# The last chunk's hand-over, the order of the last dense tiles and the final sums in a recommendation kernel

**Trace summary.** How to read it: one execution, slowest core, us unless ns; L and a number is a source line. 1 busy time by engine, 2 the same in 40 slices (tenths; PEclk the granted TensorE clock), 3 DMA queues, 4 the chain that set the end, 5 groups by cost and what they waited for, 6 DMA issues and landing times.

```text
span 2767.2 us, 66658 instructions
## 1 busy us (share of the span) xinstructions
PE 2654.6 (96%) x17928; PEld 2645.3 (96%) x17928; DVE 2275.8 (82%) x4580; ACT 1825.3 (66%) x4774; POOL 2250.2 (81%) x1912
## 2 busy tenths in 40 slices
PE   0699999999999999999999999999999999999998
PEld 0599999999999999999999999999999999999997
DVE  2688888888888888888888888888888888888874
ACT  1366666666666667666666766676676666667653
POOL 5788888888888888888888888888888888877753
PEclk9799999999999999999999999999999999999999
DMA  9754554545444454544545454444545445453431
GB/s 163 168 135 113 134 133 119 138 111 143 123 130 126 117 149 112 136 118 126 140 117 138 112 142 124 125 131 117 149 113 135 119 126 141 117 137 112 135 107 28
DMA packets 199913, 349.82 MB, mean 126 GB/s; under 512 B 66631, under 2 KB 118696, under 8 KB 199614
## 3 DMA queue, kind: packets, MB, share of 16 engines
q1 hardware_dynamic: 181758, 339.69, 44.9%
q0 software_dynamic: 10496, 2.88, 2.9%
q10 hardware_dynamic: 7488, 5.80, 0.7%
HBM read 344.29 MB, written 14.17 MB: 130 GB/s over the span
## 4 chain that ended last, share of the span: by engine, by line
PE 94%; SPq 2%; DMA 2%; DVE 1%; issue 1%; POOL 0%; ACT 0%; POOLq 0%; ACTq 0%; DVEq 0%
PE acc L618 61%; PE acc L619 28%; PE acc L642 2%; PE hrep L653 1%; DMA lin<-w 1%; SPq L312 1%; DMA odd<-lin 0%; DVE W L991 0%; PE hrep L719 0%; SPq L302 0%; SPq L317 0%; PE acc L697 0%; PE acc L698 0%; PE acc L699 0%; PE hrep L721 0%
## 5 line engine op out<-in xcount | busy, mean ns | idle before, releaser
L618 PE MATMUL acc<-W,xhi_d 128*128 128x400 f32 x5632 | 1734.0, 367 | 13.7 <-DVE xlo_d L1016 12.4
L619 PE MATMUL acc<-W,xlo_d 128*128 128x200 f32 x5632 | 1436.5, 255 | 0.0
L1016 DVE TENSOR_TENSOR xlo_d<-prod_d,xhi_d 128x512 fp32r<-128x512 f32 (+1 forms) x1536 | 983.2, 640 | 206.7 <-ACT xhi_d L772 202.6
L1008 DVE TENSOR_TENSOR prod_d<-hrep,xrep 128x512 f32<-128x512 f32 (+1 forms) x1536 | 1038.7, 677 | 109.2 <-ACT hrep L808 38.3
L539 POOL TENSOR_TENSOR xlo_p<-prod_p,xhi_p 128x512 fp32r<-128x512 f32 (+1 forms) x768 | 955.1, 1244 | 171.1 <-ACT xhi_p L766 122.7
L619 PEld LDWEIGHTS acc<-W,xlo_d 128*128 128x128 f32 x5632 | 1080.7, 192 | 0.0
L618 PEld LDWEIGHTS acc<-W,xhi_d 128*128 128x128 f32 x5632 | 1061.7, 189 | 15.3 <-DVE xlo_d L1016 13.6
L772 ACT ACTIVATE xhi_d<-prod_d 128x512 fp32r<-128x512 f32 (+1 forms) x1536 | 886.4, 578 | 229.3 <-PE acc L619 220.7
L618 PE MATMUL acc<-W,xhi_p 128*128 128x400 f32 x2944 | 917.2, 363 | 9.5 <-POOL xlo_p L539 9.5
L533 POOL TENSOR_TENSOR prod_p<-hrep_s,xrep 128x512 f32<-128x512 f32 x512 | 668.1, 1305 | 168.7 <-ACT hrep_s L803 121.4
L619 PE MATMUL acc<-W,xlo_p 128*128 128x200 f32 x2944 | 751.9, 255 | 0.0
(11 more groups left out here) (90 smaller groups left out, 925.0 us busy)
## 6 DMA issues: line engine op xcount, KB each, us to landing
xrep<-xs SPq DMA_DIRECT2D x384, 384.0 KB, 3.6
l0x<-xs SPq DMA_DIRECT2D x378, 136.5 KB
xrep<-xs SPq DMA_DIRECT2D x384, 128.0 KB, 3.9
xrep<-xs SPq DMA_DIRECT2D x128, 336.0 KB
xrep<-xs SPq DMA_DIRECT2D x128, 64.0 KB
l0x<-xs SPq DMA_DIRECT2D x378, 19.5 KB
raw<-table,idx POOLq DMA_INDIRECT x328
W<-lin SPq DMA_DIRECT2D x2, 2100.0 KB
```

What stands on the lines that cost most here:

```text
L618: pe.matmul(bank[:, 0:2 * OUTS], hi, w, start=first, stop=last, skip_group_check=True)
L619: return pe.matmul(bank[:, 0:OUTS], lo, w[:, 0:OUTS], start=False, stop=last, skip_group_check=True)
L1008: nc.vector.tensor_tensor(to, h, xrep[:, (par + layer - 1) % 2, a:a + count, :], ALU.mult).then_inc(s_prod_d, 1)
L1016: op = nc.vector.tensor_tensor(xlo_d[:, slot, 0:split], bank[:, 0:split], xhi_d[:, slot, 0:split].bitcast(F32), ALU.subtract)
```

**Starting point.**

- time, median of 3: 2768.95 us (2767.6 to 2770.64)
- profiled execution: 2769.01 us, span 2767.2 us
- busy share: TensorE, DVE, POOL, ACT: 96%, 82%, 81%, 66%
- chain that ended last, TensorE's share: 94%
- last tile of step 127 on TensorE starts: 2695.15 us
- first and last tile of step 128 start: 2700.82 and 2711.17 us
- turns of dense tiles 5, 6 and 7 start: 2745.18, 2750.85 and 2753.88 us
- DVE begins the last dense dot: 2762.53 us

**Reference program.**

```python
inputs = emb[feature_ids] * feature_vals[:, :, None]          # [1024, 39, 16]
h, finals = inputs, []
for i in range(3):
    x = jnp.einsum('bhd,bmd->bhmd', h, inputs).reshape(B, -1, 16)
    x = relu(jnp.einsum('bcd,oc->bod', x, Ws[i]) + bs[i][None, :, None])
    if i != 2: h, direct = x[:, :100], x[:, 100:]
    else:      direct = x
    finals.append(direct)
cin_result = jnp.sum(jnp.concatenate(finals, axis=1), axis=-1)
d = relu(inputs.reshape(B, -1) @ dnn_W0.T + dnn_b0)
d = relu(d @ dnn_W1.T + dnn_b1)
out = (jnp.concatenate((cin_result, d), axis=1) @ fc_W.T + fc_b)[:, 0]
return out + jnp.sum(input_biases, axis=1)
```

**Modification.** In step 127 the last h of layer 1 is taken, turned and spread inside the step, after groups D8 and D9, and is written where layer 0's spread h lay. Step 128 therefore reads that place; its first P product and its first two D products are issued from step 127 like those of any other step. Layer 2's last sum goes to the PSUM bank of layer 0, and the evacuation of layer 2's sum for chunk 126 moves behind step 128's group D6. The dense tiles use the other two banks. For the last dense tile TensorE turns tile 6 before the second product of tile 5, not after it. The sums over chunks and features are issued ahead of the last dense dot.

```diff
+        def bank_of(layer, c):
+            return acc[0] if layer == 2 and isinstance(c, int) and c == LAST else acc[layer]
+        def spread_of(i, layer):
+            return (0, CHUNKS + 1) if isinstance(i, int) and i == CHUNKS else (layer - 1, i + 2 - layer)
...
 # POOL
             for i in range(2 + DIM * (TILES - 1), CHUNKS):
-                step(i, i % 2, p_groups(i + 1)[0] if i < LAST else None)
-            product(CHUNKS, 0, p_groups(CHUNKS)[0])
+                step(i, i % 2, p_groups(i + 1)[0])
             step(CHUNKS, 0, None)
 # TensorE
+            def turn_last():
+                pe.wait_ge(s_hbuf[1], CHUNKS)
+                pe.wait_ge(s_prod_d, d_num(LAST, 5) + 1)
+                pe.transpose(hrep[0][:, 0, :], hbuf[1][:], ident[:]).then_inc(s_turn[0], 1)
...
                     multiply(i, kind, g)
+                    if (kind, g) == ("D", 8) and layers == (1, 2):
+                        turn_last()
-                    if (kind, g) == ("D", 10) and 1 in layers:
+                    if (kind, g) == ("D", 10) and 1 in layers and 0 in layers:
                         turn(1, i, i)
...
             def dense_first(tile):
-                bank, s = acc[tile % 2], tile % 3
+                bank, s = acc[1 + tile % 2], tile % 3
...
+                if tile == TILES - 1:
+                    dense_turn(tile - 1)
                 if tile >= 2:
                     dense_second(tile - 2)
-                if tile >= 1:
+                if 1 <= tile < TILES - 1:
                     dense_turn(tile - 1)
 # ACT
-                if layers == (2,):
-                    spread(1, i - 1, i - 1)
-                    high(i, "P", p_groups[0])
-                    low_copy(2, i - 2, i - 1)
...
-                    elif 1 in layers and 2 in present(i + 1) and present(i + 1) != (2,):
-                        high(i + 1, kind, 0 if 0 in present(i + 1) else 2)
+                    elif 1 in layers and 2 in present(i + 1):
+                        high(i + 1, kind, p_groups_of(i + 1)[0])
...
+                    if (kind, g) == ("D", 8) and layers == (1, 2):
+                        take(1, i)
+                    if (kind, g) == ("D", 9) and layers == (1, 2):
+                        spread(1, i, i)
+                    if (kind, g) == ("D", 6) and layers == (2,):
+                        low_copy(2, i - 2, i - 1)
 # DVE
+                    if d == 8 and layers == (1, 2):
+                        evacuate(1, i)
+                    if d == 6 and layers == (2,):
+                        evacuate(2, i - 2)
...
-                step(i, i % 2, d_groups(i + 1)[0:2] if i < LAST else [])
-            evacuate(2, LAST - 1)
-            product(CHUNKS, 0, d_groups(CHUNKS)[0])
-            product(CHUNKS, 0, d_groups(CHUNKS)[1])
+                step(i, i % 2, d_groups(i + 1)[0:2])
             step(CHUNKS, 0, [])
...
             dense_dot(TILES - 2)
-            dense_dot(TILES - 1)
             for layer in range(3):
                 dve.wait_ge(s_dot[layer], CHUNKS)
... (the sums over chunks and features)
             dve.wait_ge(s_fin, 5)
+            dense_dot(TILES - 1)
             dve.wait_ge(s_ddot, TILES)
```

More of the change, by code:

```diff
@@ L523, in product @@
                 elif k == 4:
-                    pool.wait_ge(s_hrep[1], i * 2 - 1)
+                    l, count = spread_of(i, 2)
+                    pool.wait_ge(s_hrep[l], count * 2 - 1)
                 if some(n - 2):
@@ L531, in product @@
                 else:
-                    one, many = hrep_s[layer - 1][:], xrep[:, (par + layer - 1) % 2, a:a + count, :]
+                    one, many = hrep_s[spread_of(i, layer)[0]][:], xrep[:, (par + layer - 1) % 2, a:a + count, :]
                 nc.gpsimd.tensor_tensor(to, one.unsqueeze(1).broadcast_to([P, count, P]), many,
@@ L630, in multiply @@
                 first, last = (kind, g) in (("P", 0), ("D", 0), ("D", 6)), (kind, g) in (("P", 1), ("P", 3), ("D", 11))
-                if first and some(c):
+                bank = bank_of(layer, c)
+                if first and bank is not acc[layer]:
+                    pe.wait_ge(s_hbuf[0], CHUNKS)
+                elif first and some(c):
                     pe.wait_ge((s_hbuf[0], s_hbuf[1], s_dot[2])[layer], c)
@@ L641, in multiply @@
                     if layer > 0 and t == LAST_T:
-                        mm = pe.matmul(acc[layer][:, 0:2 * OUTS], hi, w, start=start, stop=end,
+                        mm = pe.matmul(bank[:, 0:2 * OUTS], hi, w, start=start, stop=end,
                                        skip_group_check=True)
                     else:
-                        mm = split_tile(acc[layer], hi, lo, w, start, end)
+                        mm = split_tile(bank, hi, lo, w, start, end)
                 mm.then_inc(done, 1)
@@ L689, in dense_first @@
             def dense_first(tile):
-                bank, s = acc[tile % 2], tile % 3
+                bank, s = acc[1 + tile % 2], tile % 3
                 pe.wait_ge(s_dxlo, tile + 1)
+                if tile == 1:
+                    pe.wait_ge(s_dot[2], LAST)
                 if tile >= 2:
@@ L782, in low_copy @@
                     act.wait_ge(s_acc[layer], c)
-                nc.scalar.activation(acc_lo[:, layer, :], acc[layer][:, OUTS:2 * OUTS],
+                nc.scalar.activation(acc_lo[:, layer, :], bank_of(layer, c)[:, OUTS:2 * OUTS],
                                      ACT.Copy).then_inc(s_acclo[layer], 1)
@@ L796, in spread @@
             def spread(l, c, i):
-                act.wait_ge(s_turn[l], c + 1)
-                if some(c):
-                    act.wait_ge(s_prod_p, p_num(i, 3 + 2 * l) + 1)
+                if l == 1 and isinstance(c, int) and c == LAST:
+                    l = 0
+                    act.wait_ge(s_turn[0], CHUNKS + 1)
+                    act.wait_ge(s_prod_p, p_num(LAST, 3) + 1)
+                else:
+                    act.wait_ge(s_turn[l], c + 1)
+                    if some(c):
+                        act.wait_ge(s_prod_p, p_num(i, 3 + 2 * l) + 1)
                 h = hrep[l][:, 0, :]
@@ L808, in spread, with p_groups_of @@
                 nc.scalar.activation(hrep[l][0:P - 4, 1, :], h[0:P - 4, :], ACT.Copy).then_inc(s_hrep[l], 1)
+            def p_groups_of(i):
+                return [g for kind, g in step_order(i) if kind == "P"]
             def step(i):
@@ L813, in step @@
                 inner = not (isinstance(i, int) and i < 1)
-                p_groups = [g for kind, g in step_order(i) if kind == "P"]
-                if layers == (2,):
-                    spread(1, i - 1, i - 1)
-                    high(i, "P", p_groups[0])
-                    low_copy(2, i - 2, i - 1)
+                p_groups = p_groups_of(i)
                 for kind, g in step_order(i):
@@ L897, in _ @@
                     act.wait_ge(s_dt, tile - 1)
-                nc.scalar.activation(dense_h[tile % 2][:, 0:DNN], acc[tile % 2][:, 0:DNN], ACT.Relu).then_inc(s_dh, 1)
+                nc.scalar.activation(dense_h[tile % 2][:, 0:DNN], acc[1 + tile % 2][:, 0:DNN],
+                                     ACT.Relu).then_inc(s_dh, 1)
                 if tile + 3 < TILES:
@@ L994, in product @@
                 n, layer, tiles = d_num(i, d), layer_of("D", d), tiles_of("D", d)
+                l, spreads = spread_of(i, layer)
                 if d % 6 == 0:
-                    dve.wait_ge(s_hrep[layer - 1], (i + 2 - layer) * 2)
+                    dve.wait_ge(s_hrep[l], spreads * 2)
                 if d in (0, 2, 4):
@@ L1003, in product @@
                 if d % 6 == 5:
-                    h = hrep[layer - 1][:, 1:1 + count, :]
+                    h = hrep[l][:, 1:1 + count, :]
                 else:
-                    h = hrep[layer - 1][:, 3 - d % 6 // 2 if d % 6 < 4 else 0, :].unsqueeze(1).broadcast_to(
+                    h = hrep[l][:, 3 - d % 6 // 2 if d % 6 < 4 else 0, :].unsqueeze(1).broadcast_to(
                         [P, count, P])
@@ L1024, in evacuate @@
                 dve.wait_ge(s_acclo[layer], c + 1)
-                nc.vector.tensor_tensor(acc[layer][:, 0:OUTS], acc[layer][:, 0:OUTS], acc_lo[:, layer, :],
+                bank = bank_of(layer, c)
+                nc.vector.tensor_tensor(bank[:, 0:OUTS], bank[:, 0:OUTS], acc_lo[:, layer, :],
                                         ALU.add).then_inc(s_acc[layer], 1)
@@ L1029, in evacuate @@
                 nc.vector.scalar_tensor_tensor(
-                    out=spent[:, 0:n], in0=acc[layer][:, o:o + n], scalar=0.0, in1=fcw[:, f:f + n],
+                    out=spent[:, 0:n], in0=bank[:, o:o + n], scalar=0.0, in1=fcw[:, f:f + n],
                     op0=ALU.max, op1=ALU.mult,
@@ L1051, in step @@
                         evacuate(0, i + 1)
-                    if d == 9 and 1 in layers:
+                    if d == 9 and 1 in layers and 0 in layers:
                         evacuate(1, i)
+                    if d == 8 and layers == (1, 2):
+                        evacuate(1, i)
```

(4 more changed lines are left out.)

**Forecast.** TensorE was taken to bound the kernel, with only few late waits and the tail after its last matmul winnable. 2768.95 us minus 7 (dense end 6, sums 1) minus 0.6 (seam) gave about 2761.4 us, range 2758.6 to 2764.4.

**Effect.** New time over old: 0.9966, so close to no change.

The changed kernel takes 2759.87 us (median of 6, 2758.88 to 2763.07) against 2769.44 us for the kernel before in the same 6 rounds. The ratio is 0.9966, 95% interval 0.9955 to 0.9977, so about 9.4 us less. The profiled execution took 2760.82 us, its span 2759.0 us.

What follows compares the result with a forecast made beforehand.

Steps and rivals of the forecast that it cites:

- the dense end: From the turn of dense tile 5 to the last dense dot: about 11.3 us instead of 17.35, 6 us less.
- the seam: Between steps 127 and 128: 1.7 us gained, most perhaps lost to the clock, so counted as 0.6 us less.
- the new path: Turn 5 to last dot, with turn 6 ahead of tile 5's second product (about 2.2 us): about 11.3 us.
- two new waits: TensorE around step 128: about 2.4 us for the low part of P5, 1.2 us for D7's low part.
- a second fall of the clock: At the seam, behind the new waits: worth about 1.5 us, may take most of the 1.7 us gained.
- Moving the sums ahead of the last dot: Between last dot and score: 1.45 us of sums move into DVE's idle time, all but about 0.4; 1 us less.
- The way to no gain: Seam waits grow, each with a clock fall; last two products at half clock: about 2769 us; chance within 0.2% 0.15.

**Why the time came out as forecast, and which terms were mis-sized.**

The main cause: two waits of TensorE near the end, 5.3 us ahead of step 128 and 2.4 us before the turn of the last dense tile, became 3.0 us in two pieces and next to none, and the stretches at half clock behind both are gone. Turning dense tile 6 before tile 5's second product is worth 4.4 us, and the earlier hand-over of layer 1's last h 3.8 us; the sums ahead of the last dot add 1.3 us. These are differences of mean stage times between traces of kernels with and without the part. They add up to 9.5 us, where 9.4 was measured (2759.87 us against 2769.44, ratio 0.9966, interval 0.9955 to 0.9977). Alone, the dense order took 4.2 us off (ratio 0.9985, interval 0.9976 to 0.9994) and the hand-over 2.5 us (0.9991, 0.9982 to 1.0000); the sums alone showed no difference (1.0003, 0.9994 to 1.0013). These times are too coarse to divide the gain; the traces divide it.

**The forecast of 2761.4 us held; two of its terms missed, in opposite directions.** That it came within 1.5 us is in part luck: the dense end gave 1.6 us less than forecast, the seam 3.2 us more.

- *The dense end, from the turn of dense tile 5 to the last dense dot, was forecast at 6 us, 2.4 us of waiting and the rest from the clock. The mechanism was right, the size was not: it gave 4.4 us.* The wait for tile 7's ReLU went, all but 0.07 us. That the slow products behind it came from the clock was shown by filling the wait with 12 unused matmuls: turn 7 started as late as before, and the last two products ran at full clock, 5.63 us from turn 7 to the last dot instead of 8.65. But the forecast took the 8.65 us of one execution for the cost of every one. In three more kernels that kept the old dense order, one execution of each, the same stretch behind the same wait took 7.00, 7.14 and 7.28 us; against the 5.64 us at full clock the low clock cost 1.35 to 3.0 us, 1.9 on average. And the new path was put at 11.3 us, where 11.9 was measured: a second product takes about 2.6 us, not 2.2. The 2.2 us count all 12 matmuls at the usual pace of 0.18 us, but around the product's first matmul and those on 16 rows three starts lie 0.27 to 0.29 us apart, and the next instruction follows 0.27 to 0.41 us behind the last.
- *The seam, from layer 1's last tile in step 127 to the last tile of step 128, was forecast at 0.6 us: two new waits of 2.4 and 1.2 us and a second fall of the clock. It gave 3.8 us.* The waits were named rightly: the low part of P5, GpSimd's last group of step 127, comes behind GpSimd's first product for step 128, and the low part of D7 in step 128 comes behind the evacuation of layer 2's sum. They measured 2.08 and 0.94 us. The step that failed is the fall of the clock: in all three traces with the new hand-over the clock stayed full after both waits, and in all four with the old one it fell after 5.3 us. The seam gains 2.3 us of waiting, where 1.7 was forecast, and about 1.5 us net of clock.
- *Moving the sums ahead of the last dot was forecast at 1 us, with 0.4 us of them still in the way.* They ended at 2755.56 us, TensorE's last matmul at 2755.57, and the last dot began 0.11 us behind that matmul, where it began 0.04 us behind it with the dense order alone. So at most about 0.07 us was in the way, and the gain was 1.3 us.
- The way to no gain, two long waits at the seam and a low clock in the last products, did not occur: before the turn of dense tile 7 TensorE idles 0.07 us, and the clock was full to the last product.

On the low clock the Trainium skill, "TensorE: Matmul & The Clock Gate", in "Part 1: The HAM clock gate", says that the clock is either 1.2 or 2.4 GHz and that at its start the same kernel shows different numbers of slow matmuls. The traces agree on the levels: a granted 0.52 over 5 us is the lower one almost throughout. The slow stretch here lies behind a wait and not at the start, and it varied too: the same wait of 2.4 us, in four kernels, was followed by slow stretches worth 1.35 to 3.0 us.

**What to carry to other kernels.**

Where TensorE waits for a chain through other engines, look for independent matmuls that can stand in that wait: here one call moved up took out 2.4 us of waiting and, on average, 1.9 us of low clock. Price the low clock from several executions: here one trace showed 3.0 us, three others 1.35 to 1.65 us. Where an engine works in order, a product issued early for the next step holds up everything behind it until its input is there, so the old wait can return, shorter, in another place: here 2.08 us before P5.

**What the runs showed of the hardware.**

Whether the clock falls after a wait does not follow from the wait's length alone. In step 126, which no experiment touches, TensorE waits for P5 in every trace: after 1.74, 1.75, 1.76 and 2.56 us the clock fell (granted 0.66 to 0.83 from 2675 to 2680 us), after 1.58, 1.60 and 2.03 us it did not (1.00), and neither did it after the 2.08 us that TensorE waits in the kernels with the new hand-over, three times of three. After 2.44 us before the turn of dense tile 7 it fell four times of four, for stretches of different length; after the 5.3 us ahead of step 128 four times of four, with that step, from its first to its last tile, at 10.3 us in two traces and 11.65 us in the other two. What decides it was not tried and stays open.
